# ScalarE's products summed by accumulating transfers instead of GpSimd's arithmetic

**Trace summary.** How to read it: one execution, slowest core, us unless ns; L and a number is a source line. 1 busy time by engine, 2 the same in 40 slices (tenths; PEclk the granted TensorE clock), 3 DMA queues, 4 the chain that set the end, 5 groups by cost and what they waited for, 6 DMA issues and landing times.

```text
span 428.2 us, 10938 instructions; the slowest of 8 cores (425.3 to 428.2 us)
## 1 busy us (share of the span) xinstructions
PE 398.4 (93%) x2729; PEld 262.5 (61%) x2729; DVE 386.0 (90%) x1499; ACT 339.3 (79%) x1074; POOL 359.7 (84%) x572
## 2 busy tenths in 40 slices
PE   5998798799999999999999999999999999989982
PEld 4676576667766666666666666666665655544420
DVE  4369779999999999999999999999989999888877
ACT  3366755578889898888888889888888877977983
POOL 6457634749999899999998999998889888989984
PEclk9999989999999999999999999999999999999998
DMA  5522201000011111111111011000000000010011
GB/s 166 92 65 66 58 15 48 25 2 28 26 49 52 49 51 52 51 50 51 51 51 43 10 51 51 26 26 27 25 28 27 26 26 27 25 52 25 26 50 49
DMA packets 11185, 18.40 MB, mean 43 GB/s; under 512 B 1267, under 2 KB 3059, under 8 KB 11124
## 3 DMA queue, kind: packets, MB, share of 16 engines
q1 hardware_dynamic: 10980, 17.51, 13.4%
q10 hardware_dynamic: 144, 0.20, 0.2%
HBM read 9.31 MB, written 8.39 MB: 41 GB/s over the span
## 4 chain that ended last, share of the span: by engine, by line
PE 68%; DVE 11%; ACT 7%; issue 7%; POOL 6%; DVEq 0%; ACTq 0%; POOLq 0%
PE pq L466 10%; PE px L512 10%; PE px L514 9%; PE px L513 9%; PE t L378 8%; PE t L429 5%; DVE acc L1054 4%; ACT prod L654 3%; PE t L384 3%; POOL xn L753 2%; DVE st L903 1%; PE pk L415 1%; PE px L466 1%; PE pq L401 1%; PE pq L403 1%
## 5 line engine op out<-in xcount | busy, mean ns | idle before, releaser
L654 ACT ACTIVATE prod<-px,gate 128x128 f32<-128x128 f32 x512 | 148.6, 395 | 13.8 <-PE px L514 12.7
L1054 DVE SCALAR_TENSOR_TENSOR acc<-px,gate,acc 128x128 f32<-128x128 f32 x312 | 107.2, 343 | 1.8
L512 PE MATMUL px<-we_h,x2h 128*128 128x512 f16 x256 | 96.9, 379 | 5.4 <-DVE acc L1054 3.0
L514 PE MATMUL px<-we_h,x2l 128*128 128x512 f16 x256 | 97.0, 379 | 0.0
L513 PE MATMUL px<-we_l,x2h 128*128 128x512 f16 x256 | 97.0, 379 | 0.0
L805 POOL TENSOR_TENSOR prod<-prod 128x1280 f32<-128x1280 f32 (+1 forms) x31 | 86.2, 2780 | 4.7 <-ACT prod L654 4.7
L753 POOL TENSOR_SCALAR xn<-xa,nmean,rs 128x128 f32<-128x128 f32 x128 | 55.4, 448 | 20.9 <-ACT rs L608 20.9
L770 POOL TENSOR_SCALAR xn<-x,nmean,rs 128x128 f32<-128x128 f32 x128 | 55.4, 447 | 0.2 <-ACT rs L608 0.2
L466 PE MATMUL pq<-mix,qt 128*128 128x256 f32 x224 | 54.3, 385 | 0.0
L813 POOL TENSOR_TENSOR prod<-prod 128x640 f32<-128x640 f32 (+1 forms) x31 | 46.0, 1483 | 0.1
L1054 DVE SCALAR_TENSOR_TENSOR acc<-px,gate,x 128x128 f32<-128x128 f32 x104 | 36.1, 347 | 10.5 <-PE px L514 9.9
(11 more groups left out here) (169 smaller groups left out, 971.5 us busy)
## 6 DMA issues: line engine op xcount, KB each, us to landing
xa<-in_x SPq DMA_DIRECT2D x32, 256.0 KB, 2.7
out<-acc SPq DMA_DIRECT2D x31, 256.0 KB, 2.0
prod<-in_L_ffn_expert_w SPq DMA_DIRECT2D x1, 512.0 KB
out<-acc SPq DMA_DIRECT2D x2, 128.0 KB, 1.7
wq<-in_L_conv_w_qkv ACTq DMA_DIRECT2D x1, 192.0 KB, 3.6
wo<-in_L_conv_w_out SPq DMA_DIRECT2D x1, 64.0 KB, 4.6
bo<-in_L_conv_b_out SPq DMA_DIRECT2D x1, 64.0 KB, 6.1
ln_s<-in_L_conv_ln_scale SPq DMA_DIRECT2D x1, 64.0 KB, 9.3
```

The lines of the kernel that those rows point to most:

```text
L512: mm(bank, hi, we_h[:, w], start=True, stop=False)
L514: mm(bank, lo, we_h[:, w], start=False, stop=True).then_inc(S["exps" if half else "expv"], 1)
L654: last = af(prod[:, m % 2, e, tile_of(t)], unit_bank(m, 2 * t + 1)[:, e * P:(e + 1) * P], ACT.Copy, scale=gate[:, m % 2, t, HALF + e:HALF ...
L1054: v.scalar_tensor_tensor(out=a, in0=unit_bank(m, 2 * t)[:, e * P:(e + 1) * P], scalar=gate[:, m % 2, t, e:e + 1], in1=x2[:, m % X2, tile_o ...
```

**Timings so far.**

- median time: 428.9 us
- profiled execution: 429.99 us
- its span, slowest core: 428.2 us
- busy: TensorE, VectorE, ScalarE, GpSimd: 93%, 90%, 79%, 84%
- chain that ended last: TensorE, VectorE, ScalarE, issue, GpSimd: 68%, 11%, 7%, 7%, 6%
- the pair sums on GpSimd, line 805: x31, 86.2 us, 2780 ns each
- the second sums, line 813: x31, 46.0 us, 1483 ns each
- the sums into `acc`, line 829: x31, 39.3 us, 1268 ns each

**Computes.**

```python
x = x + conv_ref(ln_c(x), w_qkv, w_out, b_out, ln_scale)
#   q = softmax over 32 channels of a head, k = softmax over the 4096 tokens
#   context = k^T v per head; out = layernorm((context q) w_out + b_out) * ln_scale
t = x.reshape(B, H * W, C)
t = t + ffn_ref(ln_t(t), router_w, router_b, expert_w, expert_b)
#   top_p, top_i = top_k(softmax(x @ router_w + router_b), 2), normalised
#   expert_out = einsum("bnd,edc->bnec", x, expert_w) + expert_b
#   out = sum over the two chosen experts of top_p * expert_out
```

**Patch.** For units 0 to 28 the three sums on GpSimd (pairs, second sum, sum into `acc`) become transfers that GpSimd issues, from SBUF to SBUF, and that add to their destination. `pairs` and `ysum` stay in the slot after ScalarE's products, later in GpSimd's order, and the addition of the last tile (`sum3`, still arithmetic), the sum into `acc` (`y`) and the store move one slot on. `prod` gets a third buffer, and ScalarE waits for `y` of unit m - 3. Units 29 and 30 keep the arithmetic; unit 31 is finished by VectorE as before. The drain's and the tail's orders are changed in the same way as the main one.

```diff
+SUMMED_BY_DMA = 29
+PR = 3
...
-    sum3=16, pairs=16, ysum=16, y=16, store=17, finish=15,
+    pairs=16, ysum=16, sum3=17, y=17, store=18, finish=15,
...
-        pool=("qn prepare xn1 xn2 gb pairs gc ysum gate sum3 y gap"),
+        pool=("qn prepare xn1 sum3 y xn2 gb gc pairs gate ysum gap"),
...
-        prod = sb("prod", [P, 2, HALF, (T + 1) * P])
+        prod = sb("prod", [P, PR, HALF, (T + 1) * P])
...
+        def wait_y(eng, m):
+            if m < 0:
+                return
+            if summed_by_dma(m):
+                eng.wait_ge(y_in[m % 2], 16 * (m // 2 + 1))
+            else:
+                eng.wait_ge(S["y"], m - SUMMED_BY_DMA + 1)
...
                 if t == 0:
-                    at_least(act, S["y"], m - 1)
+                    wait_y(act, m - PR)
...
                 pool.wait_ge(S["prod"], m * T + T)
                 at_least(pool, S["prod3"], sum3_before(m + 1))
+                if summed_by_dma(m):
+                    gp.dma_start(prod[:, r, 0:2, groups], prod[:, r, 2:4, groups], accum_op=ALU.add).then_inc(pairs_in, 16)
+                    return
...
+                if summed_by_dma(m):
+                    pool.wait_ge(pairs_in, 16 * (m + 1))
+                    gp.dma_start(prod[:, r, 0, groups], prod[:, r, 1, groups], accum_op=ALU.add).then_inc(ysum_in, 16)
+                    return
...
                 pool.wait_ge(S["acc"], accs_before(m + 1))
                 at_least(pool, S["sum3"], sum3_before(m + 1))
...
+                if summed_by_dma(m):
+                    pool.wait_ge(ysum_in, 16 * (m + 1))
+                    at_least(pool, y_in[m % 2], 16 * (m // 2))
+                    gp.dma_start(acc[:, m % 4, :], prod[:, m % PR, 0, 0:T * P], accum_op=ALU.add).then_inc(y_in[m % 2], 16)
+                    return
```

More of the change, by code:

```diff
@@ L138 @@
         act=("shrink kexp qtc prepare prod.0 ke hi2 qexp e2p prod.1 lo2 cn prod.2 cnt rlog nmean rexp prod3 prod.3 e2"),
-        pool=("qn xn2 pairs gb ysum gc sum3 prepare gate y gap"),
+        pool=("qn sum3 y xn2 gb gc pairs prepare gate ysum gap"),
         dve=("x2.0 weigh.0.0 x2.1 weigh.0.1 x2.2 x2.3 lo2 weigh.0.2 mix st2.0 weigh.0.3 weigh.1.0 qmax weigh.1.1 qsub "
@@ L147 @@
         act=("prod.0 e2p hi2 prod.1 lo2 prod.2 rlog prepare nmean rexp prod3 prod.3 e2"),
-        pool=("xn2 pairs prepare gb ysum gc sum3 gate y gap"),
+        pool=("sum3 y xn2 pairs prepare gb gc gate ysum gap"),
         dve=("x2.0 weigh.0.0 weigh.0.1 weigh.0.2 weigh.0.3 weigh.1.0 weigh.1.1 weigh.1.2 x2.1 weigh.1.3 x2.2 x2.3 prepare "
@@ L266, in metaformer_kernel @@
         y_out = [sem(f"s_y_out{r}") for r in range(4)]
+        pairs_in, ysum_in = sem("s_pairs_in"), sem("s_ysum_in")
+        y_in = [sem(f"s_y_in{r}") for r in range(2)]
         block = ctx.enter_context(nc.Block())
@@ L297, in accs_before, with summed_by_dma @@
             return (T - 1) * HALF * m + HALF * sum(g < m for g in FOUR_ON_DVE)
+        def summed_by_dma(m):
+            return m < SUMMED_BY_DMA
+        def wait_y(eng, m):
[5 more added lines that the diff above has]
+                eng.wait_ge(S["y"], m - SUMMED_BY_DMA + 1)
         def sum3_before(m):
@@ L344, in _ @@
                 if 0 <= m < M:
-                    sp.wait_ge(S["y"], m + 1)
+                    wait_y(sp, m)
                     if m < M - 1:
@@ L349, in _ @@
                         sp.dma_start(out_v[m][:, half_of(0)], acc[:, m % 4, half_of(0)]).then_inc(y_out[m % 4], 16)
-                        sp.wait_ge(S["y"], M + 1)
+                        wait_y(sp, M)
                         sp.dma_start(out_v[m][:, half_of(1)], acc[:, m % 4, half_of(1)]).then_inc(y_out[m % 4], 16)
@@ L650, in products @@
                 if t == 0:
-                    at_least(act, S["y"], m - 1)
+                    wait_y(act, m - PR)
                 act.wait_ge(S["exps"], m * T + t + 1)
                 for e in range(HALF):
-                    last = af(prod[:, m % 2, e, tile_of(t)], unit_bank(m, 2 * t + 1)[:, e * P:(e + 1) * P], ACT.Copy,
+                    last = af(prod[:, m % PR, e, tile_of(t)], unit_bank(m, 2 * t + 1)[:, e * P:(e + 1) * P], ACT.Copy,
                               scale=gate[:, m % 2, t, HALF + e:HALF + e + 1])
@@ L662, in products_last @@
                     act.wait_ge(S["expv"], m * T + T)
-                    at_least(act, S["y"], m - 1)
+                    wait_y(act, m - PR)
                     for e in range(HALF):
-                        last = af(prod[:, m % 2, e, tile_of(T)], unit_bank(m, 2 * T - 2)[:, e * P:(e + 1) * P], ACT.Copy,
+                        last = af(prod[:, m % PR, e, tile_of(T)], unit_bank(m, 2 * T - 2)[:, e * P:(e + 1) * P], ACT.Copy,
                                   scale=gate[:, m % 2, T - 1, e:e + 1])
@@ L801, in sum_pairs @@
                     return
-                r, groups = m % 2, slice(0, (T + 1 if m not in FOUR_ON_DVE else T) * P)
+                r, groups = m % PR, slice(0, (T + 1 if m not in FOUR_ON_DVE else T) * P)
                 pool.wait_ge(S["prod"], m * T + T)
                 at_least(pool, S["prod3"], sum3_before(m + 1))
+                if summed_by_dma(m):
+                    gp.dma_start(prod[:, r, 0:2, groups], prod[:, r, 2:4, groups], accum_op=ALU.add).then_inc(pairs_in, 16)
+                    return
                 gp.tensor_tensor(prod[:, r, 0:2, groups], prod[:, r, 0:2, groups], prod[:, r, 2:4, groups], ALU.add).then_inc(S["pairs"], 1)
@@ L810, in sum_products @@
                     return
-                r, groups = m % 2, slice(0, (T + 1 if m not in FOUR_ON_DVE else T) * P)
-                pool.wait_ge(S["pairs"], m + 1)
+                r, groups = m % PR, slice(0, (T + 1 if m not in FOUR_ON_DVE else T) * P)
+                if summed_by_dma(m):
+                    pool.wait_ge(pairs_in, 16 * (m + 1))
+                    gp.dma_start(prod[:, r, 0, groups], prod[:, r, 1, groups], accum_op=ALU.add).then_inc(ysum_in, 16)
+                    return
+                pool.wait_ge(S["pairs"], m - SUMMED_BY_DMA + 1)
                 gp.tensor_tensor(prod[:, r, 0, groups], prod[:, r, 0, groups], prod[:, r, 1, groups], ALU.add).then_inc(S["ysum"], 1)
@@ L817, in sum_last @@
                 if m not in FOUR_ON_DVE:
-                    pool.wait_ge(S["ysum"], m + 1)
+                    if summed_by_dma(m):
+                        pool.wait_ge(ysum_in, 16 * (m + 1))
+                    else:
+                        pool.wait_ge(S["ysum"], m - SUMMED_BY_DMA + 1)
                     at_least(pool, y_out[m % 4], 16 * (m // 4))
-                    gp.tensor_tensor(acc[:, m % 4, tile_of(T - 1)], prod[:, m % 2, 0, tile_of(T)], x2[:, m % X2, tile_of(T - 1)], ALU.add)\
+                    gp.tensor_tensor(acc[:, m % 4, tile_of(T - 1)], prod[:, m % PR, 0, tile_of(T)], x2[:, m % X2, tile_of(T - 1)], ALU.add)\
                         .then_inc(S["sum3"], 1)
@@ L827, in sum_output @@
                 at_least(pool, S["sum3"], sum3_before(m + 1))
-                pool.wait_ge(S["ysum"], m + 1)
-                gp.tensor_tensor(acc[:, m % 4, :], acc[:, m % 4, :], prod[:, m % 2, 0, 0:T * P], ALU.add).then_inc(S["y"], 1)
+                if summed_by_dma(m):
+                    pool.wait_ge(ysum_in, 16 * (m + 1))
+                    at_least(pool, y_in[m % 2], 16 * (m // 2))
+                    gp.dma_start(acc[:, m % 4, :], prod[:, m % PR, 0, 0:T * P], accum_op=ALU.add).then_inc(y_in[m % 2], 16)
+                    return
+                pool.wait_ge(S["ysum"], m - SUMMED_BY_DMA + 1)
+                gp.tensor_tensor(acc[:, m % 4, :], acc[:, m % 4, :], prod[:, m % PR, 0, 0:T * P], ALU.add).then_inc(S["y"], 1)
             run_slots("pool", dict(xn1=normalise_x1, qn=normalise_q, xn2=normalise_x2, gap=gates_gap,
@@ L1061, in finish @@
                     return
-                r, groups = m % 2, half_of(h)
+                r, groups, done = m % PR, half_of(h), M - 1 - SUMMED_BY_DMA + h
                 dve.wait_ge(S["prod"], m * T + (h + 1) * T // 2)
-                dve.wait_ge(S["pairs"], m + h)
+                dve.wait_ge(S["pairs"], done)
                 v.tensor_tensor(prod[:, r, 0:2, groups], prod[:, r, 0:2, groups], prod[:, r, 2:4, groups], ALU.add).then_inc(S["pairs"], 1)
-                dve.wait_ge(S["pairs"], m + h + 1)
-                dve.wait_ge(S["ysum"], m + h)
+                dve.wait_ge(S["pairs"], done + 1)
+                dve.wait_ge(S["ysum"], done)
                 v.tensor_tensor(prod[:, r, 0, groups], prod[:, r, 0, groups], prod[:, r, 1, groups], ALU.add).then_inc(S["ysum"], 1)
-                dve.wait_ge(S["ysum"], m + h + 1)
+                dve.wait_ge(S["ysum"], done + 1)
                 dve.wait_ge(S["acc"], accs_before(m) + (h + 1) * (T // 2) * HALF)
-                dve.wait_ge(S["y"], m + h)
+                dve.wait_ge(S["y"], done)
                 v.tensor_tensor(acc[:, m % 4, groups], acc[:, m % 4, groups], prod[:, r, 0, groups], ALU.add).then_inc(S["y"], 1)
```

**Forecast.** TensorE was taken to set the pace; GpSimd's cycle of 11.8 to 13.9 us against 11.5 would cost about 20 main slots 6 to 48 us, less the drain's gain of up to 6. Forecast 441 us, range 421 to 480.

**Outcome.** The kernel now needs 24.9% more time.

The changed kernel takes 536.35 us, before 429.61 us in the same comparison: a ratio of 1.2492, 95% interval 1.2457 to 1.2526. That is 107 us more, and far outside the range of 421 to 480.

A forecast was written before the change was run, and what follows sets the result against it.

The forecast's parts named there:

- TensorE sets the pace in the main stage: Main stage, 190 to 230 us: TensorE busy all 40 us, so freeing GpSimd there relieves an engine that is not first limit.
- the wait between the first and the second transfer: GpSimd, each slot: waits for the first transfer to land before issuing the second, only the small gate product in between.
- The sum for it: GpSimd's cycle per main slot: 5.6 + 5.3 + three issues, 11.8 to 13.9 us against 11.5.
- The term for the first transfer: First transfer, if accumulation also fetches its destination: 2.0 us and another 1 MB at 3.3 us a MB, 5.3 us.
- The issues: Three transfer issues on GpSimd per slot: cost unknown, taken as 0.3 to 1 us each.
- The rest of the cycle: GpSimd's slot without the three sums: about 11.3 - 5.7 = 5.6 us.
- only some 20 main slots pay: Main slots: about 20 lose 0.3 to 2.4 us each, 6 to 48 us, less the gain in the drain.
- the drain gives up to 6 us back: Mostly in the drain, where GpSimd is in the chain, 6% of the span: a gain of up to 6 us.
- The likeliest time: Whole kernel: 441 us, a modest loss from weighing both cases; slower by over 2% given 0.50.
- one in which the destination costs nothing extra: First transfer: wait about 3.2 us, GpSimd's cycle fits the slot, and only the drain's gain is left.

**Why the prediction was wrong.**

The change made the kernel 107 us slower, 536.35 against 429.61 us. The main cause is that GpSimd, which takes its instructions in order, stands still in each slot of units 0 to 28 until the first accumulating transfer has landed, because the second sum needs it and is next but one in its order: in the middle of the run 5.9 us of idle time a slot, 125.1 us over all 29 units, of which what GpSimd saves in arithmetic hides a part. With the second sum issued one slot later and every transfer kept, the kernel took 443.11 us; with nothing but that wait put back, 523.3 us. So the standstill is worth 80 to 93 us. That includes a lower clock of TensorE, which comes with the wait: its mean granted clock on the profiled core was 0.940 with the wait and 0.991 without; how many us go through the clock stays open. Of the rest, the new order, in which the final sum stands ahead of the normalisation of x2, is 8 us beside the transfers (443.11 against 435.14 us) and 12 with arithmetic (442.06 against 430.34), and the transfers, with another slot of delay and another buffer of `prod` and `acc`, are about 5 us (435.14 against 430.34).

Point by point:

- That TensorE sets the pace in the main stage, so that freeing GpSimd gains nothing there, held: with transfers, without the standstill and with the old place of the normalisation, GpSimd is busy for 30.02 of 40 us in place of 39.29, TensorE for 40.00 of 40 as before, and the time is no better (435.14 us).
- That the wait between the first and the second transfer would close a cycle on GpSimd longer than the slot was the right mechanism. The sum for it was 11.8 to 13.9 us and the cycle measured 15.12 us. The term for the first transfer, 5.3 us from a plain store's 2.0 us and the plain queue's 3.3 us a MB, was too small: it lands in 6.7 us. GpSimd's own queue (software) took 35.8% of 16 engines over 533.9 us for 34.94 MB, counted once, which is 5.5 us a MB. The issues were within their range: a row of 0.9 us each, but the next instruction starts 0.6 us after it (at 227.50 and 228.10 us in one main slot). The rest of the cycle, taken as 5.6 us, came to 6.8 (15.12 less 7.06 from the first issue to the second, less 0.60 and 0.65 for the other two), of which 0.75 are short waits between its steps. A main slot lost 3.6 us where 0.3 to 2.4 were allowed.
- The step that failed outright is that only some 20 main slots pay and the drain gives up to 6 us back. The drain's slots pay as well. They are shorter, 9.5 us before, but the first transfer still takes 5.9 us for 640 KB and 5.2 for 512 KB to land there, and GpSimd stops for the second landing too (23.2 us for the first and 13.8 for the second from 370 to 515 us): 10 drain slots went from 95.3 to 132.8 us. The clock granted to TensorE also fell there, to 0.86 from 470 to 520 us, where it was 1.00 before from 380 to 420; its share of the loss was not tried. The gain in the drain was a loss of 38 us, a third of the whole.
- The order was not costed at all. `sum3` and `y` were put ahead of a step for which TensorE waits: with the sums in arithmetic and the new order, its weight loads waited 18.2 us for that normalisation, against 2.1 before.
- The likeliest time was a weighing of two cases, one in which the destination costs nothing extra and the first transfer is waited for some 3.2 us. That one was not so: the transfer took 6.7. (By its own terms that cycle, 9.7 to 11.8 us, did not fit at its upper end either.) What makes it long, fetching the destination or the way in which GpSimd issues it, stays open, as no run has a plain transfer of that size: 256 KB landed in 3.3 us accumulated, in 3.1 loaded and in 2.1 stored.

The Trainium skill (DMA: Bandwidth & Descriptors, "Anatomy of one DMA — SWDGE (gpsimd) path") says that the transfer engines never wait on a semaphore, but that the issuing engine's sequencer does so ahead of the dispatch; the trace agrees, with 5.89 us of idle time ahead of the issue of the second sum. The Trainium skill (DMA: Bandwidth & Descriptors, the same section) fits a transfer as 2.0 us plus its bytes at 436 GB/s, which gives an estimate of 3.5 us for the 640 KB of the first one; here it takes 6.7, and the measurement decides. The Trainium skill (DMA: Bandwidth & Descriptors, "Rules for kernel authors") says that an accumulation reads its destination and writes it later; the estimate by the fit with twice the bytes is 5.0 us, still under what the trace shows.

**What to carry to other kernels.**

Work that is given from an in-order engine to transfers leaves it only if no step behind the issue waits for the landing: put the dependent issue a slot later and pay with a buffer. In the main stage a landing of 7.9 us that nobody waited for held nothing up here. Look up which steps other engines wait for before anything is put ahead of them; 1.7 us of sums in front of one normalisation cost nearly 12 us in all. And where another engine was full, relieving a neighbour brought nothing here, even with next to no loss.

**What the runs showed of the hardware.**

- Accumulating transfers from SBUF to SBUF landed in medians of 3.3 us for 256 KB, 3.7 for 320, 5.2 for 512 and 6.7 for 640 in the changed kernel. Plain transfers of 256 KB beside them took 2.1 us (stores to device memory) and 3.1 (loads from it).
- The landing went with what was in flight: the 640 KB took 8.0 us when the second sum of 320 KB was issued just ahead of them. Plain stores can be held up too: with every transfer kept, the second sum a slot later and the normalisation of x2 first, those of 256 KB took 6.7 us against 2.0 before, and no computing engine waited for them.
- In that same run the transfer engines were busy for 0.73 of the stretch from 190 to 230 us, against 0.13 before, and TensorE stayed at 40.00 of 40 us with a granted clock of 1.00 (2.4 GHz) and 290 matmuls against 291: that traffic by itself did not slow it.
